# The terms of two graph attentions, split from one block into bound, shares and row store, with a condition around the branch sums

### What does this kernel compute?

```python
def gat_conv(x, src, dst, W, att_src, att_dst, bias, heads, out_c, concat):
    N = x.shape[0]
    xh = (x @ W).reshape(N, heads, out_c)
    a_src = jnp.sum(xh * att_src, axis=-1)
    a_dst = jnp.sum(xh * att_dst, axis=-1)
    alpha = a_src[src] + a_dst[dst]
    alpha = jax.nn.leaky_relu(alpha, NEG_SLOPE)
    m = jax.ops.segment_max(alpha, dst, num_segments=N)
    e = jnp.exp(alpha - m[dst])
    s = jax.ops.segment_sum(e, dst, num_segments=N)
    coef = e / s[dst]
    msg = xh[src] * coef[:, :, None]
    out = jax.ops.segment_sum(msg, dst, num_segments=N)
    ...
    return out + bias
h = gat_conv(x, s, d, W1, att_src1, att_dst1, b1, heads=8, out_c=16, concat=True)
h = jax.nn.elu(h)
out = gat_conv(h, s, d, W2, att_src2, att_dst2, b2, heads=1, out_c=128, concat=False)
```

### What does the change do?

`attention_terms` becomes `source_bound`, which computes the flag and the bound alone and also puts the bound into the slot that the wide stages fill with exact maxima. The shares are then computed by `target_shares`, and the row is stored by `store_rows`, in both cases after the first part of the wide stages and for either value of the flag; the second part of the wide stages has a condition of its own behind the sums. `branch_sums` runs only where the flag is 0, by a condition on each engine. The save of the terms to DRAM (`kept`) and `terms_back`, which read them again, are gone. The second attention's scaling moves into `target_shares`.

The five engines of `branch_sums` get the same edit; the diff shows one of them.

```diff
@@ -1814,109 +1814,52 @@
                 link(dve.scalar_tensor_tensor(out=z[:, 1, :], in0=z[:, 0, :], scalar=SLOPE, in1=z[:, 0, :],
                                               op0=ALU.mult, op1=ALU.max))
                 dve.tensor_tensor(g.att[:, 2, :], g.att[:, 1, :], z[:, 1, :], ALU.subtract)
-                dve.scalar_tensor_tensor(out=g.att[:, 3, :], in0=g.att[:, 1, :], scalar=SLOPE, in1=z[:, 1, :],
-                                         op0=ALU.mult, op1=ALU.subtract)
-
-
-def terms_back(nc, k, g):
+                ins = dve.scalar_tensor_tensor(out=g.att[:, 3, :], in0=g.att[:, 1, :], scalar=SLOPE, in1=z[:, 1, :],
+                                               op0=ALU.mult, op1=ALU.subtract)
+                if g.n == 2:
+                    link(ins)
+                    link(dve.tensor_scalar(g.att[:, 1, :], g.att[:, 1, :], k.top[:, 0:1], 0.0, ALU.add, ALU.max))
+                    dve.tensor_scalar(g.att[:, 1, :], g.att[:, 1, :], SLOPE - 1.0, None, ALU.mult)
+
+
+def source_bound(nc, k, g):
+
     with ExitStack() as ctx:
-        m = Memory(nc, ctx, f"back{g.n}")
-        loaded = m.sem("loaded")
-        with nc.Block() as block:
-            @block.sync
-            def _(sp):
-                sp.dma_start(g.att[:, 0:2, :], g.kept).then_inc(loaded, 16)
-
-            @block.vector
-            def _(dve):
-                dve.wait_ge(loaded, 16)
-                dve.tensor_scalar(g.att[:, 4, :], g.att[:, 0, :], SLOPE, None, ALU.mult)
-
-
-def attention_terms(nc, k, g):
-
-
-
-
-    heads = g.heads
-    with ExitStack() as ctx:
-        m = Memory(nc, ctx, f"terms{g.n}")
+        m = Memory(nc, ctx, f"bound{g.n}")
         ends = m.sb("ends", [P, 2], F32)
         end = m.sb("end", [1, 3], F32)
         ones = m.sb("ones", [1, P], F32)
-        z = m.sb("z", [P, 2, TILES * heads], F32)
-        rows = m.sb("rows", [TILES, heads, P], F32)
         pT, pB = m.ps("pT", [1, 2, P]), m.ps("pB", [P, 1])
-        pR = m.ps("pR", [TILES, 2 * BANK])
         chain, ends_ready, turned, end_ready, spread = (
             m.sem(n) for n in ("chain", "ends_ready", "turned", "end_ready", "spread"))
-        scaled, rows_turned, rows_ready, stored = (
-            m.sem(n) for n in ("scaled", "rows_turned", "rows_ready", "stored"))
-        row_terms = g.att[:, 1, :] if g.n == 1 else z[:, 1, :]
-        dram = g.dst_row if g.n == 1 else g.scale_row
         with nc.Block() as block:
-            @block.sync
-            def _(sp):
-                if g.n == 1:
-                    sp.dma_start(g.kept, g.att[:, 0:2, :]).then_inc(stored, 16)
-                sp.wait_ge(rows_ready, 1)
-                sp.dma_start(dram.rearrange("h (t p) -> t h p", p=P), rows[:, :, :]).then_inc(stored, 16)
-                sp.wait_ge(stored, 32 if g.n == 1 else 16)
-
             @block.vector
             def _(dve):
                 link = Chain(dve, chain)
+                dve.memset(ones[:, :], 1.0)
                 dve.tensor_reduce(ends[:, 0:1], g.att[:, 0, :], AX_X, ALU.max)
                 link(dve.tensor_reduce(ends[:, 1:2], g.att[:, 0, :], AX_X, ALU.min))
                 dve.tensor_scalar(ends[:, 1:2], ends[:, 1:2], -1.0, None, ALU.mult).then_inc(ends_ready, 1)
-                dve.memset(ones[:, :], 1.0)
                 dve.wait_ge(turned, 1)
                 dve.tensor_reduce(end[:, 0:2], pT[:, :, :], AX_X, ALU.max).then_inc(end_ready, 1)
                 dve.wait_ge(end_ready, 1)
                 link(dve.tensor_tensor(end[:, 2:3], end[:, 0:1], end[:, 1:2], ALU.add))
                 dve.tensor_scalar(k.wide[:, :], end[:, 2:3], SPREAD, None, ALU.is_gt)
                 dve.wait_ge(spread, 1)
-                for j, scale in enumerate((1.0, SLOPE, -1.0)):
+                for j, scale in enumerate((1.0, SLOPE, -1.0, -SLOPE)):
                     dve.tensor_scalar(k.top[:, j:j + 1], pB[:, :], scale, None, ALU.mult)
-                link(dve.tensor_scalar(k.top[:, 3:4], pB[:, :], -SLOPE, None, ALU.mult))
-                if g.n == 1:
-                    link(dve.tensor_scalar(z[:, 0, :], g.att[:, 1, :], k.top[:, 0:1], None, ALU.add))
-                    link(dve.scalar_tensor_tensor(out=z[:, 1, :], in0=z[:, 0, :], scalar=SLOPE, in1=z[:, 0, :],
-                                                  op0=ALU.mult, op1=ALU.max))
-                    dve.tensor_tensor(g.att[:, 2, :], g.att[:, 1, :], z[:, 1, :], ALU.subtract)
-                    dve.scalar_tensor_tensor(out=g.att[:, 3, :], in0=g.att[:, 1, :], scalar=SLOPE, in1=z[:, 1, :],
-                                             op0=ALU.mult, op1=ALU.subtract)
-                else:
-                    link(dve.tensor_scalar(z[:, 0, :], g.att[:, 1, :], k.top[:, 0:1], 0.0, ALU.add, ALU.max))
-                    dve.tensor_scalar(z[:, 1, :], z[:, 0, :], SLOPE - 1.0, None, ALU.mult).then_inc(scaled, 1)
+                dve.tensor_copy(g.att[:, 2, :], pB[:, 0:1].broadcast_to([P, TILES * g.heads]))
             @block.tensor
             def _(pe):
-                def turn_rows():
-                    by_head = row_terms.rearrange("p (t h) -> p h t", h=heads)
-                    for h in range(heads):
-                        ins = pe.transpose(pR[:, h * P:(h + 1) * P], by_head[:, h, :], k.ident[:, :])
-                    ins.then_inc(rows_turned, 1)
-
-                if g.n == 1:
-                    turn_rows()
                 pe.wait_ge(ends_ready, 1)
                 for j in (0, 1):
                     ins = pe.transpose(pT[:, j, :], ends[:, j:j + 1], k.ident[:, :])
                 ins.then_inc(turned, 1)
                 pe.wait_ge(end_ready, 1)
                 pe.matmul(pB[:, :], ones[:, :], end[:, 0:1], start=True, stop=True).then_inc(spread, 1)
-                if g.n == 2:
-                    pe.wait_ge(scaled, 1)
-                    turn_rows()
-
-            @block.scalar
-            def _(act):
-                act.wait_ge(rows_turned, 1)
-                nc.scalar.activation(rows.rearrange("t h p -> t (h p)"), pR[:, 0:heads * P],
-                                     ACT.Copy).then_inc(rows_ready, 1)
 def turn_counts(nc, k, tag, wide_only=False):
@@ -2379,7 +2322,7 @@
         with nc.Block() as block:
             @block.sync
             def _(sp):
-                with on_path(sp, k, None):
+                with on_path(sp, k, False):
                     def load_rows(e, h):
                         for x, chunk in enumerate(CHUNKS):
                             at = cols(*chunk)
...
@@ -2917,7 +2860,6 @@
     g.n, g.heads, g.x = n, heads, x_dram
     if n == 1:
         g.table = nc.dram_tensor(f"table{n}", [heads, P, TILES, D // heads + 1], F32).ap()
-        g.kept = nc.dram_tensor(f"kept{n}", [P, 2, TILES * heads], F32).ap()
     g.sums = nc.dram_tensor(f"att_sums{n}", [heads, P, TILES, D // heads + 1], F32).ap()
     g.src_rows = nc.dram_tensor(f"src_rows{n}", [heads, NP], F32).ap()
     g.dst_row = nc.dram_tensor(f"dst_row{n}", [heads, NP], F32).ap()
@@ -2931,19 +2873,20 @@
         else:
             g.tab = m.sb("tab", [P, TILES, D + 1], F32)
             gat_middle(nc, a, k, before, g)
-        attention_terms(nc, k, g)
-        if n == 1:
-            branch_sums(nc, k, g)
-        else:
-            scaled_sums(nc, a, k, g)
+        source_bound(nc, k, g)
         with wide_stages(nc, k):
-            if n == 1:
-                terms_back(nc, k, g)
             turn_counts(nc, k, f"turn_back{n}")
             store_rows(nc, k, g, [(0, g.src_rows)], f"srows{n}", None)
             gat_max(nc, k, g)
             turn_counts(nc, k, f"turn{n}")
-            target_shares(nc, k, g)
+        target_shares(nc, k, g)
+        if n == 1:
+            store_rows(nc, k, g, [(1, g.dst_row)], f"drow{n}", None)
+            branch_sums(nc, k, g)
+        else:
+            store_rows(nc, k, g, [(1, g.scale_row)], f"srow{n}", None)
+            scaled_sums(nc, a, k, g)
+        with wide_stages(nc, k):
             store_rows(nc, k, g, [(2, g.dst_rows[0]), (3, g.dst_rows[1])], f"drows{n}", None)
             gat_sums(nc, k, g, None)
             if n == 2:
```

More of the change, by code:

```diff
@@ L2418, in _ @@
             def _(pool):
-                with on_path(pool, k, None):
+                with on_path(pool, k, False):
                     pool.wait_ge(parts_ready, 1)
@@ L2442, in _ @@
             def _(act):
-                with on_path(act, k, None):
+                with on_path(act, k, False):
                     act.wait_ge(copied, 1)
@@ L2469, in _ @@
             def _(dve):
-                with on_path(dve, k, None):
+                with on_path(dve, k, False):
                     dve.sem_inc(reduced, 2 * len(groups))
@@ L2515, in _ @@
             def _(pe):
-                with on_path(pe, k, None):
+                with on_path(pe, k, False):
                     pe.sem_inc(tiles_done, TILES)
```

### What did one profiled run look like?

The page is one execution under the profiler, slowest core; times in us unless marked ns, Lnnn a source line. Parts: engine busy times, 40 slices in busy tenths (PEclk is TensorE's granted clock), DMA queues, the critical chain, the costliest instruction groups (busy, mean ns, idle before and its releaser), DMA issues. The chain is left out here.

```text
span 2000.6 us, 56404 instructions
## 1 busy us (share of the span) xinstructions
PE 1641.9 (82%) x23017; PEld 1481.7 (74%) x23017; DVE 1450.6 (73%) x2380; ACT 1239.6 (62%) x1982; POOL 881.2 (44%) x549
## 2 busy tenths in 40 slices
PE   4599999975588883388889888893799799999995
PEld 1599999974476662287778777783799698898895
DVE  6788899853587775489999999994788454444445
ACT  1365666631355552298889888993566476666665
POOL 0689999820445543098888887900000000000000
PEclk9799999996699997688999998997899899999998
DMA  1100000002211121411110111001100100000001
GB/s 59 40 15 14 13 15 12 16 8 79 61 36 47 46 56 29 116 41 43 44 18 33 44 43 44 6 4 44 42 18 9 32 26 1 4 1 4 17 1 53
DMA packets 74762, 61.56 MB, mean 31 GB/s; under 512 B 21582, under 2 KB 67425, under 8 KB 74417
## 3 DMA queue, kind: packets, MB, share of 16 engines
q1 hardware_dynamic: 71191, 55.50, 9.8%
q0 software_dynamic: 3328, 2.56, 0.6%
HBM read 43.94 MB, written 14.10 MB: 29 GB/s over the span
## 5 line engine op out<-in xcount | busy, mean ns | idle before, releaser
L2463 ACT ACTIVATE branch_mask<-branch_row,att_att 128x3126 bf16<-128x3126 f32 (+1 forms) x208 | 458.5, 2288 | 47.8 <-DMA att_sums<-branch_mask 36.6
L2735 PE MATMUL sage_acc<-sage_cr,sage_hl 128*128 128x448 f32 x1750 | 378.7, 371 | 11.0 <-DVE sage_hl L2851 11.0
L497 POOL DMA_INDIRECT swp_slab<-records,e_rows x100 | 311.4, 3114 | 92.7 <-POOLq L120 56.4
L2540 PE MATMUL branch_acc<-branch_v,branch_mask 128*128 128x102 bf16 (+1 forms) x5000 | 299.9, 214 | 62.6 <-DVE branch_mask L2490 38.9
L2735 PEld LDWEIGHTS sage_acc<-sage_cr,sage_hl 128*128 128x128 f32 x1750 | 323.7, 189 | 37.0 <-DVE sage_hl L2851 11.2
L2761 ACT ACTIVATE sage_cr<-k_C 128x896 fp32r<-128x896 bf16 x250 | 235.6, 946 | 148.0 <-PE sage_acc L2735 142.9
L2496 DVE TENSOR_TENSOR branch_mask<-branch_mask,k_C 128x3126 bf16<-128x3126 bf16 (+1 forms) x208 | 312.4, 1548 | 16.8 <-ACT branch_mask L2463 15.3
L2540 PEld LDWEIGHTS branch_acc<-branch_v,branch_mask 128*128 128x128 bf16 (+1 forms) x5000 | 256.4, 100 | 89.3 <-DVE branch_mask L2490 43.1
L2821 DVE CAST sage_cr<-k_C 128x896 fp32r<-128x896 bf16 x250 | 127.5, 510 | 207.7 <-PE sage_acc L2735 207.7
L2688 POOL TENSOR_TENSOR sage_xr<-sage_xr,sage_b 128x640 f32<-128x640 f32 x5 | 7.8, 1577 | 471.2 <-DMA sage_xr<-x 471.2
L419 PE MATMUL swp_pw<-swp_hot,swp_low_hot 128*128 128x100 bf16 x1568 | 198.8, 216 | 12.4 <-DVE swp_hot L413 9.4
(11 more groups left out here) (307 smaller groups left out, 2882.9 us busy)
## 6 DMA issues: line engine op xcount, KB each, us to landing
branch_row<-dst_row SPq DMA_DIRECT2D x24, 384.0 KB, 5.9
mean_feat<-in_edge_attr SPq DMA_DIRECT2D x50, 144.0 KB, 2.2
branch_row<-dst_row SPq DMA_DIRECT2D x8, 411.0 KB, 6.6
table<-lin_tab SPq DMA_DIRECT2D x5, 340.0 KB, 4.8
branch_tab<-table SPq DMA_DIRECT2D x8, 212.5 KB
att_sums<-branch_mask SPq DMA_DIRECT2D x8, 212.5 KB, 2.4
mid_sums<-att_sums SPq DMA_DIRECT2D x5, 340.0 KB, 6.2
swp_slab<-records,e_rows POOLq DMA_INDIRECT x100
```

Source lines behind the costliest of these rows:

```text
L497: pool.indirect_dma_start(slab[:, t % 2, j * ROW:(j + 1) * ROW, :].rearrange("p e f -> p (e f)"), None, k.records, bass.IndirectOffsetOnAx ...
L2463: nc.scalar.activation(mask[:, slot(e, s), cols(lo, hi)], row[:, e, cols(lo, hi)], ACT.Relu, bias=g.att[:, 1, bass.ds(h + s * heads, 1)], ...
L2540: ins = pe.matmul(block_of(e, t)[0:wide.stop - wide.start], mask[:, slot(e, s), wide], v[:, s, 0:2, :, :].rearrange("p x r c -> p (x r c)" ...
L2735: ins = pe.matmul(acc[:, bank, 0:hi - lo], hl[:, part, g % RING, :], cr[:, n % CR_SLOTS, lo - first:hi - first], start=g == 0 and part == ...
```

### How fast was the old version?

| | |
|---|---|
| median of 3 runs | 2002.6 us (2000.88 to 2004.86) |
| profiled execution | 2002.6 us, span 2000.6 us |
| mean granted TensorE clock | 0.92 |
| PE, DVE, ACT busy | 1641.9, 1450.6, 1239.6 us (82%, 73%, 62%) |
| `attention_terms`, first and second attention | begin at 837.4 and 1401.9 us |
| `branch_sums` | 843.5 to 1362.0 us |
| `scaled_sums` | 1407.7 to 1565.9 us |

### What happened to the run time?

The kernel now needs 0.9% more time.

The changed kernel takes 2018.1 us (2017.2 to 2020.3) against 2003.3 us (2000.9 to 2004.9). The ratio is 1.009, with a 95% interval of 1.0072 to 1.0108, so about 18 us slower (14 to 22). The medians are of four executions each and lie 14.8 us apart; the ratio is taken from 15 executions of the changed kernel, and the other eleven were slower (median 2022.8 us). One more execution ran in a slower state, at a granted clock of 0.715, took 2215.4 us, and is left out. The profiled executions differ by as much: spans of 2019.8 and 2000.6 us.

The account below looks back on a forecast made before the run. Where the change acts, the prediction took latency, not throughput, to bound the kernel: +10.9 us in the first attention and +6.8 in the second sum to +17.7, for 2020.5 us, between 2009 and 2032, with chance 0.93 for slower.

Parts of the forecast that it names:

- Added latency lands on the end one for one: Stages between attention's linear part and sums: latency added there lengthens the whole, no engine running ahead; +17.7 us in sum.
- The first attention, forecast 17.0 us against 6.1: First attention, linear part to sums: bound 2.9, skip 4.97, shares 2.3, row store 3.0 plus 3.1, condition 0.7 us; +10.9.
- The 0.7 us for the condition: First attention: estimated cost of the condition around the branch sums, 0.7 us.
- The second attention, forecast 12.6 us against 5.8: Second attention, same stretch: bound 2.5, skip 5.0, small operations and block change 2.1, row store 3.0 us; +6.8.
- The dropped save of the terms: Save of the terms to DRAM: dropping it gives nothing back, as it lands beside the row store.
- The skip's price: Skip of wide stages ahead of the shares: leaves an engine idle 4.97 us, taken in full for the first attention.
- The step said to be the least certain: The skip of wide stages, reckoned at 4.97 us in the first attention and 5.0 in the second: the largest uncertainty.
- The doubt: At the skip: the 4.97 us of idle time may belong to the stage that follows it.
- The sum with 1 us for each: Both attentions, with each skip costing 1 us: the sum is +10 us.
- The longer gap should cost TensorE no extra slow stretch: Stages before the sums: TensorE idles there already, so the longer gap should add no slow stretch; no cost counted.
- The rival, that the branch sums fall into a better rhythm and give back some 12 us,: 520 us branch sums: better rhythm, skips costing only block changes, 2000 us; chances 0.02 faster, 0.05 within 0.2%.

### Why was the prediction right?

The forecast was 2020.5 us, from a sum of +17.7 us (on 2002.6 us that makes 2020.3), in the range of 2009 to 2032; measured were 2018.1 us and a ratio of 1.009, +18 us. The main cause of the loss is that work which stood in one block, side by side, now stands in a row, at a place where no engine has other work. One half of it, 9.6 us, is two skips over code that never runs; the other half, 9.2 us, is the split of terms, shares and row store into blocks of their own, 0.8 us of it the condition around the branch sums. With the skipped code taken out of the changed kernel, its ratio to the kernel before fell from 1.009 to 1.0043 (about 9 us, with some 5 us of uncertainty), and the two stretches from 17.6 and 13.1 us to 13.0 and 8.1; they took 6.1 and 5.8 in the kernel before.

Point by point:

- **Added latency lands on the end one for one.** Right. The two stretches grew by 11.5 and 7.3 us, and the span by 19.2. The branch sums between them took 518.5 us before and 518.8 after (from SyncE's first load to its last store), so they neither gave back nor took. That the whole span fits so closely, 18.8 of 19.2 us, is in part luck: other parts of the two traces moved by up to 1.5 us each way and cancelled.
- **The first attention, forecast 17.0 us against 6.1.** Measured 17.6. The bound took 3.2 us (forecast 2.9), the skip up to the shares 5.4 (5.0), the shares with their block change 2.1 (2.3), transposes and copy up to the store's issue 3.0 (3.0), store and condition 3.9 (3.1 + 0.7). The 0.7 us for the condition had no row behind it and was a guess; without the condition on each engine the last stretch was 3.1 us, so the condition costs 0.8 us.
- **The second attention, forecast 12.6 us against 5.8.** Measured 13.1: bound 2.5 (2.5), skip 5.9 (5.0), shares 1.9 (2.1), row store 2.9 (3.0).
- **The dropped save of the terms, forecast to give nothing back.** Right: from the row store's issue to the first load it was at most 3.13 us with the save beside it, and 3.07 us without save and condition.
- **The skip's price, taken from the idle time behind the scaled sums.** The step said to be the least certain held: 4.97 us there, 5.36 and 5.88 us here. Part of that is luck. The 4.97 us were those of a skip over 540 instructions of VectorE, the new ones go over some 300, and a skip over 231, the same code in each program, cost 4.25 us in the changed kernel but 1.75 us once the first skipped part was left out. The row could not tell that the new skips would be of the dear kind. The doubt, that the idle time belongs to the stage that follows and not to the skip, is answered: with nothing between condition and target VectorE idled 1.3 us before the same stage, and with the condition left out too 0.72 us. The sum with 1 us for each was +10 us, and with only the near branch left the two stretches were indeed 10.1 us longer than before (13.6 and 8.5 us against 6.1 and 5.8).
- **A change that the sum left out.** Before, the skip behind the branch sums let VectorE start 3.3 us after SyncE's first load (1369.68 against 1366.35 us); after, with less code in that condition, 0.2 us (1379.51 against 1379.31 us). That brought little, as the first sums land only about 4.0 us after that load in both; the load itself came 0.3 us sooner after the last store (4.0 us, not 4.4).
- **The longer gap should cost TensorE no extra slow stretch.** Nothing shows that it did. In the first 8 us of the scaled sums the share of TensorE's full clock was 0.78 before and 0.62 after, a larger share of the lower of its two levels (1.2 and 2.4 GHz), and the scaled sums took 159.1 us, not 158.2:

```profile
1413.33:1421.33 8.00, 8.00 (x57) 8.00 (x57) 7.82 (x7) 5.50 (x8) 4.09 (x2) 0.78 0.10 30
```

```profile
1432.65:1440.65 8.00, 8.00 (x45) 8.00 (x46) 7.57 (x7) 4.54 (x7) 3.77 (x2) 0.62 0.12 36
```

  The windows are of the kernel before and of the changed one; the columns are the stretch, its length, busy time and count of PE, PEld, DVE, ACT and POOL, the granted clock, the DMA share and GB/s. 57 products against 45 in equal time. But two other kernels with a longer gap than before had nearly the same clock there, or a higher one. These are the same windows with the condition around the branch sums removed from the changed kernel, and with its first skipped part emptied:

```profile
1434.11:1442.11 8.00, 8.00 (x55) 8.00 (x56) 8.00 (x7) 5.28 (x8) 3.73 (x2) 0.76 0.17 48
```

```profile
1432.53:1440.53 8.00, 8.00 (x57) 7.88 (x58) 8.00 (x7) 5.51 (x8) 3.87 (x2) 0.81 0.03 9
```

  From the first instruction of the terms or the bound to the first product of the scaled sums it was 11.4 us before (clock 0.78) and 18.7 after (0.62), but 18.0 and 15.0 us in these two (0.76 and 0.81), and 14.3 and 13.5 us with the skipped part left out and with the skip alone in the old kernel (0.70 and 0.65). The clock does not follow the length of the gap. The scaled sums took 158.5 to 159.8 us in these four, so whether the 0.9 us are scatter or come from the change stays open.
- **The rival, that the branch sums fall into a better rhythm and give back some 12 us,** did not come up: 518.5 and 518.8 us. The rhythm can vary, but to the slower side: three further traces, with other edits, had 521.3 to 522.1 us.

That the 4 to 5 us belong to the skipped code, and not to the flag, the branch or the block, is shown: with an empty condition they are gone. That they are the fetch of the code behind the branch is an inference from the packets. In the 5.4 us of VectorE's idle time the only DMA traffic of the changed kernel is four packets of instructions, the last of which lands 0.6 us before VectorE goes on; in the 1.3 us with the short branch there is none. The Trainium skill describes such a fetch on its page "Runtime: NRT & Kernel Launch", section "Instruction fetch mechanics": prefetch is sequential, and "a taken branch whose target isn't in the current 2-page window forces a DMA fetch of the target page before execution can continue". The trace agrees as far as it goes, with the four packets and 4.1 and 4.6 us for VectorE beyond the 0.6 us of flag and branch. Which of the instruction queues serves which engine, and when a branch over hundreds of instructions escapes this price, no run here tells.

### What carries over to other kernels?

A conditional stage that is never run is not free: in most places here it cost VectorE 4 to 6 us of idle time when it was jumped over. Do not reckon that price by the length of the code: over 231 instructions it was 4.25 us in one program and 1.75 in another. Read it from the trace at the place itself. Put such a skip where transfers or other work can run under it: beside the row loads the two skips cost about 6 us (3 to 9), in front of work that everything waits for they cost 9.6. And before splitting a block of short steps, add up which of them ran side by side: the bound, the shares and the row store had shared a block of 6.1 us, and took 13.0 us one after the other, 0.8 of them for the condition around the sums.

### What did the runs show of the hardware?

- Flag read and branch with a near target: 0.6 us over a block change of 0.72 us. With a target some 300 instructions further on for VectorE: 4.6 and 5.2 us over it (5.36 and 5.88 us idle), and 3.5 and 4.4 us in the kernel without the condition around the branch sums (4.22 and 5.12 us idle before the same instructions). The same skip thus varies by about 1 us between programs that differ elsewhere.
- The length of the skipped code does not set the price: VectorE idled 4.97 us over 540 instructions, 4.25 us over 231, and 1.74 and 1.75 us over the same 231 in two other programs.
- The price is each engine's own. SyncE, with some 30 instructions to jump over, was 1.8 us behind VectorE's last work where a plain block change took 0.9 us, and VectorE needed 4.58 us at that same skip.
